# A decoder layer on one core: rotated expert loop, reordered attention junction, earlier row numbers

### What does this kernel compute?

```python
x = x + _L0_attn_ref(_layernorm(x), weight_qkv, weight_proj)
x = x + _L0_xattn_ref(_layernorm(x), ctx_1024, mask, Wq, Wk, Wv, Wo)
x = x + _L0_ffn_ref(_layernorm(x), gate, w0, w1, wo)

def _L0_ffn_ref(x, gate_kernel, w0_kernel, w1_kernel, wo_kernel):
    top_k_weights, top_k_indices = jax.lax.top_k(x @ gate_kernel, 2)
    combine = softmax(top_k_weights) placed by one_hot(top_k_indices, 8)
    h0 = jnp.einsum('bsd,edm->bsem', x, w0_kernel)
    h1 = jnp.einsum('bsd,edm->bsem', x, w1_kernel)
    inter = jax.nn.silu(h0) * h1
    return jnp.einsum('bse,bsem,emd->bsd', combine, inter, wo_kernel)
```

### Which lines change?

In the first part the key products are made one step earlier, the order of `start` and its banks are changed, and the mask's bias is computed inside the tail and not behind the layer norm's statistics. In the second part SyncE reads the first two row numbers before it waits for the last scatters, ScalarE splits the first two experts' output weights ahead of the first tile with other waits, and two runs of small filler passes (`keep_busy`) are shorter. In the third part each tile's work on TensorE is cut into `begin` (first half of `hidden`) and `finish` (all else), and the loop's turn falls between the two. Its core:

```diff
@@ -809,11 +809,12 @@
     H0_BANKS, H1_BANKS, XT_BANK, IT_BANK, Y_BANK = ("q", "t"), ("s0", "s1"), "o0", "o1", "y0"
 
     MASK_AT = cm.last_step - 6
-    tail = {cm.last_step - 1: [("k", 0, 0)], cm.last_step: [("k", 0, 1)]}
+    tail = {cm.last_step - 2: [("k", 0, 0)], cm.last_step - 1: [("k", 0, 1)]}
     for i, s in enumerate((1, 1, 2, 2, 3, 4, 5, 5)):
         tail.setdefault(cm.last_step + s, []).append(("m", 0, i))
-    start = [("v", 0, 0), ("v", 0, 1)] + [("vw", 0, g) for g in range(3)] + \
-            [("xt", 0, c) for c in range(HC)] + [("vw", 0, g) for g in range(3, NG)]
+    start = [("v", 0, 0), ("v", 0, 1)] + [("vw", 0, g) for g in range(5)] + \
+            [("xt", 0, c) for c in range(HC)] + [("vw", 0, g) for g in range(5, NG)]
+    START_BANKS = ("t", "o0", "o1", "y1", "q", "t", "s0", "s1", "o0", "o1", "y1", "s0")
 
     def fills_at(p, t, part):
 
@@ -900,7 +901,7 @@
     for i in range(NM):
         use_fill(("m", 0, i), ("s0", "s1", "q"), i)
     for i, name in enumerate(start):
-        use_fill(name, ("t", "o0", "o1", "y1", "q", "s0", "s1"), i)
+        use_fill(name, START_BANKS, i)
     for p, t in SLOTS:
         if p < PAIRS:
             for j in range(2):
@@ -1006,14 +1007,20 @@
             sp.wait_ge(y_done, NT)
 
             sp.wait_ge(x_stored, 16 * GL)
+            for g, (_, n) in enumerate(GROUPS[:GL]):
+                sp.wait_ge(scattered[g], 16 * 2 * n)
             sp.wait_ge(table_ready, 2)
-            for g, (_, n) in enumerate(GROUPS):
-                sp.wait_ge(scattered[g], 16 * 2 * n)
+
+            def row_at(q, j):
+                return sp.value_load(row_of[0:1, bass.ds(count(q, j), 1)], min_val=0, max_val=EMPTY)
+
+            first_rows = [row_at(None, j) for j in range(2)]
+            sp.wait_ge(scattered[GL], 16 * 2 * GROUPS[GL][1])
 
             def load_rows(q, j):
 
                 wait_added(sp, q, j, 1 - ROWBUFS)
-                at = sp.value_load(row_of[0:1, bass.ds(count(q, j), 1)], min_val=0, max_val=EMPTY)
+                at = first_rows[j] if q is None and j < len(first_rows) else row_at(q, j)
                 sp.dma_start(rows[:, j % ROWBUFS, :], slots[bass.ds(at, P), :]).then_inc(rows_loaded[j % ROWBUFS], 16)
                 if q is None and j == ROWBUFS - 1:
                     for e in (E - 2, E - 1):
@@ -1260,14 +1267,18 @@
             def split_we_hi(*of):
                 for e in of:
                     if e == 0:
+                        act.wait_ge(we_loaded, 16 * (E - 2))
+                        act.wait_ge(scattered[GL - 1], 16 * 2 * GROUPS[GL - 1][1])
+                    if e == 2:
                         act.wait_ge(x_stored, 16 * len(GROUPS))
-                        act.wait_ge(we_loaded, 16 * (E - 2))
                     if e == E - 2:
                         act.wait_ge(we_last_loaded, 16 * 2)
                     act.activation(We_hi[:, e, :, :], We_lo[:, e, 0:WE_CHUNKS, :].bitcast(F32), ACT.Copy)\
                         .then_inc(we_hi, 1)
                     act.activation(We_hi_last[:, e, :], We_lo[:, e, WE_CHUNKS, :].bitcast(F32), ACT.Copy)\
                         .then_inc(we_hi, 1)
+
+            split_we_hi(0, 1)
 
             def run(q, j):
                 if j == 0 and q is None:
@@ -1279,7 +1290,7 @@
                 if q is not None or j < LAST:
                     copy_hi(q, j + 1)
                 if q is None and j < PEEL:
-                    split_we_hi(*((0, 1), (2, 3), (4,), (5,), (6,), (7,), ())[j])
+                    split_we_hi(*((2,), (3,), (4,), (5,), (6,), (7,), ())[j])
                     if j in (2, 3):
                         split_hi(*range(2 * (E - 4 + j), 2 * (E - 3 + j)))
 
@@ -1522,13 +1533,13 @@
                     dve.tensor_copy(keep[:], keep_u8[:]).then_inc(mask_ready, 1)
                     dve.wait_ge(mask_ready, 1)
                     dve.tensor_tensor(ctxT[:], ctxT[:], keep[:], ALU.mult).then_inc(ctx_masked, 1)
+                    dve.tensor_scalar(bias[:], keep[:], -1.0, -NEG, ALU.add, ALU.mult).then_inc(mask_ready, 1)
                 for name in tail.get(s, []):
                     low(name)
 
             cm.attention_vector(dve, tail_lows)
             layer_norm_stats(0)
             mean_and_variance(0)
-            dve.tensor_scalar(bias[:], keep[:], -1.0, -NEG, ALU.add, ALU.mult).then_inc(mask_ready, 1)
             normalize(0)
             for name in start:
                 low(name)
@@ -1811,12 +1822,12 @@
                     if t < 3 and earlier_tile(p, t, 1):
                         transposes(*earlier_tile(p, t, 1))
                     if (p, t) == (PAIRS, 1):
-                        keep_busy(pe, bank[IT_BANK][:, 0:P], ident[:], 16)
+                        keep_busy(pe, bank[IT_BANK][:, 0:P], ident[:], 14)
                     for name in fills_at(p, t, 1):
                         fill(name)
                     if t == 3:
                         transposes(*earlier_tile(p, t, 1))
-            keep_busy(pe, bank[IT_BANK][:, 0:P], ident[:], 44)
+            keep_busy(pe, bank[IT_BANK][:, 0:P], ident[:], 40)
 
             def xt(q, j):
                 n = j // ROWBUFS + 1
@@ -1875,28 +1886,42 @@
                     held[q is None, j] = expert(q, j)
                 return held[q is None, j]
 
-            def run(q, j):
+            def begin(q, j):
+
                 e = held_expert(q, j)
                 pe.wait_ge(xt_lo, count(q, j, 1))
                 wait(pe, inter_done, q, j, -1)
-                if j <= PEEL:
+                if q is None and j <= PEEL:
                     pe.wait_ge(w_lo, min(2 * (j + 1), 2 * E))
                 hidden(q, j, e, 0, H0_BANKS, h0_full)
+
+            def finish(q, j):
+
+                e = held_expert(q, j)
                 if q is not None or j > 0:
                     before = held_expert(q, j - 1)
-                if q is not None or j > 0:
                     it(q, j - 1)
                 hidden(q, j, e, 1, H1_BANKS, h1_full)
-                if j + 1 < PEEL or PEEL <= j < PEEL + UNROLL - 1 or TILES - UNROLL <= j < LAST:
+                if q is not None or j < LAST:
                     held_expert(q, j + 1)
-                if q is not None or j < LAST:
                     xt(q, j + 1)
                 if 0 < j <= E:
                     pe.wait_ge(we_lo, 2 * j)
                 if q is not None or j > 0:
                     outputs_of(q, j - 1, before)
 
-            all_tiles(pe, run)
+            begin(None, 0)
+            for j in range(PEEL):
+                finish(None, j)
+                begin(None, j + 1)
+            with pe.Fori(0, (TILES - PEEL - UNROLL) // UNROLL) as q:
+                for j in range(PEEL, PEEL + UNROLL):
+                    finish(q, j)
+                    begin(q, j + 1)
+            for j in range(TILES - UNROLL, TILES):
+                finish(None, j)
+                if j < LAST:
+                    begin(None, j + 1)
             it(None, LAST)
             outputs_of(None, LAST, held_expert(None, LAST))
```

### What did one profiled run look like?

One profiled execution on the slowest core, in us unless ns is written; L12 is line 12 of the kernel. 1 busy time (PEld: TensorE's weight loads), 2 busy tenths in 40 slices (PEclk: granted clock), 3 DMA queues, 4 the chain that ended last, 5 costly groups with the idle time before them and its releaser, 6 DMA issues.

```text
span 888.6 us, 16550 instructions
## 1 busy us (share of the span) xinstructions
PE 841.7 (95%) x5545; PEld 740.9 (83%) x5546; DVE 562.0 (63%) x1618; ACT 460.7 (52%) x1226; POOL 292.6 (33%) x413
## 2 busy tenths in 40 slices
PE   7899999999999999999888999999778999999995
PEld 7788888888888988888767889888777888888884
DVE  5667656665565655556468888988767844444442
ACT  4776666666566665666434444463446632232321
POOL 1333323332223322333102131442574952322322
PEclk9999999999999999999999999999989999999998
DMA  9000999000000000003000000014656233332332
GB/s 325 7 2 10 314 314 248 1 1 1 1 1 1 26 1 1 1 1 96 1 25 1 1 24 1 28 46 164 227 191 202 43 57 50 53 54 48 53 54 30
DMA packets 46019, 60.15 MB, mean 68 GB/s; under 512 B 2816, under 2 KB 37760, under 8 KB 45824
## 3 DMA queue, kind: packets, MB, share of 16 engines
q1 hardware_dynamic: 38208, 47.83, 17.6%
q0 software_dynamic: 7744, 11.44, 7.0%
HBM read 30.65 MB, written 28.61 MB: 67 GB/s over the span
## 4 chain that ended last, share of the span: by engine, by line
PE 78%; DVE 10%; ACT 4%; DMA 2%; POOL 2%; issue 2%; POOLq 0%; SPq 0%; ACTq 0%
PE bank_o L47 5%; PE bank_t L495 4%; PE bank_o L48 4%; PE bank_o L49 4%; PE bank_y L47 4%; PE bank_q L47 4%; PE bank_y L48 4%; PE bank_y L49 4%; PE bank_q L48 4%; PE bank_q L49 4%; PE bank_s L47 4%; PE bank_s L48 4%; PE bank_s L49 4%; PE bank_s L487 3%; PE bank_o L41 2%
## 5 line engine op out<-in xcount | busy, mean ns | idle before, releaser
L289 POOL TENSOR_TENSOR a_prob<-a_prob,a_rinv 128x128 f32<-128x128 f32 (+1 forms) x256 | 124.2, 506 | 297.1 <-DVE a_rinv L382 295.0
L357 DVE TENSOR_TENSOR a_pT_lo<-bank_t,a_pT_hi 128x384 fp32r<-128x384 f32 x128 | 70.5, 551 | 101.7 <-ACT a_pT_hi L305 101.7
L305 ACT ACTIVATE a_pT_hi<-bank_t 128x384 fp32r<-128x384 f32 x128 | 62.9, 491 | 105.0 <-PE bank_t L495 105.0
L318 ACT ACTIVATE a_prob<-a_masked,a_negmax 128x128 f32<-128x128 f32 (+1 forms) x256 | 114.9, 461 | 0.0
L1155 POOL DMA_INDIRECT out_dram<-b_y,b_rows x39 | 63.3, 1624 | 114.8 <-DVE b_y L1610 110.5
L415 DVE CUSTOM_DVE_ANT_0 a_masked<-bank_s,a_causal 128x128 f32<-128x128 f32 (+1 forms) x256 | 80.2, 351 | 7.5 <-PE bank_s L49 7.5
L1288 ACT ACTIVATE b_interT_hi<-bank_o 128x512 fp32r<-128x512 f32 x39 | 23.4, 600 | 106.6 <-PE bank_o L1844 106.6
L357 DVE TENSOR_TENSOR a_oT_lo<-bank_o,a_oT_hi 128x512 fp32r<-128x512 f32 x64 | 44.3, 692 | 49.0 <-ACT a_oT_hi L305 49.0
L47 PE MATMUL bank_y<-a_WprojT_hi,a_oT_hi 128*128 128x256 f32 x256 | 72.6, 283 | 0.6 <-DVE a_oT_lo L357 0.6
L48 PE MATMUL bank_y<-a_WprojT_lo,a_oT_hi 128*128 128x256 f32 x256 | 72.2, 282 | 0.0
L49 PE MATMUL bank_y<-a_WprojT_hi,a_oT_lo 128*128 128x256 f32 x256 | 72.2, 282 | 0.0
(11 more groups left out here) (364 smaller groups left out, 2576.6 us busy)
## 6 DMA issues: line engine op xcount, KB each, us to landing
slots<-a_nobody SPq DMA_DIRECT2D x1, 16641.0 KB, 64.2
b_W<-in_L_ffn_w_kernel_dram SPq DMA_DIRECT2D x16, 512.0 KB, 6.6
b_rows<-slots SPq DMA_DIRECT2D x39, 129.0 KB, 2.1
b_We_lo<-in_L_ffn_wo_kernel_dram SPq DMA_DIRECT2D x8, 512.0 KB, 8.3
a_stage<-n_L_attn_weight_qkv_dram SPq DMA_DIRECT2D x5, 512.0 KB, 8.0
x_WqT<-in_L_xattn_Wq_dram SPq DMA_DIRECT2D x1, 2048.0 KB, 8.3
b_wo<-in_L_xattn_Wo_dram SPq DMA_DIRECT2D x1, 2048.0 KB, 8.5
x_WqT<-_L_attn_weight_proj_dram SPq DMA_DIRECT2D x3, 512.0 KB, 11.8
```

The lines of the kernel that those rows point to most:

```text
L289: pool.tensor_tensor(prob[:, u % 3, a:b], prob[:, u % 3, a:b], rinv[:, u % 4, i:i + 1].to_broadcast([P, b - a]), ALU.mult)\
L305: act.activation(dst.hi, src, ACT.Copy).then_inc(half[n], 1)
L318: act.activation(prob[:, u % 3, a:b], masked[:, u % 2, a:b], ACT.Exp, scale=-1.0, bias=negmax[:, u % 4, i:i + 1], accum_out=rowsum[:, u % ...
L357: dve.tensor_tensor(dst.lo, src, dst.hi.bitcast(F32), ALU.subtract).then_inc(free[n], 1)
```

### What were the times without the change?

| what | us |
|---|---|
| median of 3 runs (lowest to highest) | 891.77 (890.66 to 891.93) |
| the profiled execution: its own time | 890.38 |
| its span in the profile | 888.6 |
| TensorE (PE) busy | 841.7 (95%) |
| VectorE (DVE) busy | 562.0 (63%) |
| ScalarE (ACT) busy | 460.7 (52%) |
| GpSimd (POOL) busy | 292.6 (33%) |

### What was predicted before the run?

The prediction took PE, 95% busy, as the bound, so the change gains what it takes from PE's idle time. Terms of 5.5, 2.5 and 0.5 us sum to 8.5 us, giving 883.3 us, range 880.0 to 888.0 us.

### Faster or slower?

About level: a run takes 0.39% less time than it did.

| kernel | median, us | lowest to highest | ratio to before, 95% interval |
|---|---|---|---|
| before | 891.63 | 890.01 to 891.93 | |
| the whole change | 888.64 | 887.02 to 889.65 | 0.9961 [0.9948, 0.9974] |

What follows compares the result with a forecast made beforehand.

Steps and rivals of the forecast that it cites:

- The junction: Between the attentions: shorter PE waits for keys, values and last folded values, less something lost to ScalarE and VectorE; 5.5 us gain.
- The start of the experts: Ahead of the first expert tile: rows asked for a little earlier, against GpSimd's earlier splits meeting VectorE's; 0.5 us gain.
- nearly cancel: At the expert stage's start: earlier row requests and VectorE's W splits slowed beside GpSimd almost offset, leaving 0.5 us gain.
- its worst case: Two W splits slowed 1.7 us, first tile late, turn gaps half a microsecond wider, earlier junction swallowed: about 893 us.
- the sum: Whole kernel: gains of 5.5 us between the attentions, 2.5 us in the expert loop, 0.5 us at its start; 8.5 us.
- The loop: Expert loop: PE idles 3.8 us over seven turns; rotated, the turn runs while six passes are queued; 2.5 us gain.
- two register reads in a row instead of one: At the expert loop's turn: two register loads ahead of the next work, so part of the 3.8 us gap may remain.

### Why was the prediction wrong?

The main cause of the measured 3.0 us: reordering the junction of the attentions gains about 5.8 us, and the start of the expert stage gives back 2.8 us of it. With the first part of the change alone, the junction's, the kernel took 885.33 us, against 891.12 us of before beside it; the whole change took 888.64 us. With the junction's part and the changed start of the experts, and the loop as before, it took 887.75 us.

The junction was forecast at 5.5 us, and that held. The three waits of PE, 2.2 us for the keys, 2.6 us for the values and 1.5 us for the last folded values, shrank to 0.9 us in all. In the two profiled executions the first scores stand 5.4 us earlier (462.23 to 456.83 us), and the last rank product, which numbers the tokens of the last routing group, 5.75 us (663.84 to 658.09 us), so the cross-attention passed the gain on.

The start of the experts was forecast as a gain of 0.5 us, by the step that earlier rows of the first tile and slower splits of W, the weights of the hidden passes, "nearly cancel". This step failed; the start cost 2.8 us by the beginning of the third tile (counted from the last rank product, 27.10 us against 24.33 us). Three things go into it:

- The earlier rows were worth nothing. VectorE's six splits of W ended at 677.02 us before the change (670.12 us plus 6.90 us) and its work on the first tile's rows began at 677.19 us, behind ScalarE's copy of them. However early the rows came, VectorE would have begun on them 0.17 us sooner at most. That was to be read from the trace of before.
- GpSimd's early splits of the output weights slowed VectorE's splits of W, as the prediction feared with 1.7 us for its worst case: from 6.90 to 8.51 us, 1.6 us, and the first tile started 1.35 us later. With GpSimd's splits put back late, VectorE's took 6.90 us again. The early splits gave 1.1 us back one tile later (4.98 us from the second tile to the third, against 6.11 us with them late), where the output passes no longer wait for them. The Trainium skill, "SBUF — State Buffer", section "SBUF: two separate sides", says that a VectorE operation with two inputs from SBUF and a GpSimd operation that reads SBUF contend for one shared pair of ports, and that whichever starts first has the pair for its whole instruction. The trace agrees: of VectorE's splits the one that began during GpSimd's first split took 2.82 us, and the other five 1.22 us each.
- The clock was not in the sum at all, and it is the largest term: 2.5 us. PE idled for 3.9 us ahead of the first tile, where it was 1.0 us before and 1.4 us with the junction's part alone. Against the junction's part alone the idle time grew at both ends: it ended 1.6 us later by VectorE's slower splits, and it began 0.9 us sooner because the run of filler passes was shorter and the rows were there. The granted clock over PE's next 5.2 us was 0.50, the 1.2 GHz level, and twelve passes came 0.43 us apart, not 0.23 us. With 15 filler products put into that idle time, and all else left, the passes ran at full clock and the second tile started 2.5 us sooner. Putting back the four products that the change took off would not have filled that time: by the 3.51 us of the 15, four take about 0.9 us. With GpSimd's splits late the idle time was 1.9 us and the clock still fell. With rows and fillers as before too, in the kernel with the junction's part alone, the idle time was 1.4 us and the clock held.

The loop was forecast to gain 2.5 us, because the turn would run behind six queued passes. This step failed too: PE's gaps came to 4.4 us in 8 places, where they had been 3.8 us in 7, and the stretch from tile 8 to tile 34 (of 0 to 38) took 131.8 us against 131.5 us. The prediction had named the reason, two register reads in a row instead of one, and mis-sized it: at the loop's exit, without a jump back, two reads outlast six passes of 0.23 us by 0.28 us, and with the jump the gap is about 0.6 us, as large as it was behind shorter passes with one read. With the reads moved apart, each behind passes of its own, the gap at the turn was gone, 1.4 us of gaps were left in six places elsewhere, and the same stretch took 130.0 us. So the rotation as such is sound, and the two reads in a row ate it up. With the rotation undone and all else kept the time was 887.75 us, 0.9969 [0.9955, 0.9984] of before, and with the reads moved apart 886.73 us, 0.9947 [0.9929, 0.9965]. By their intervals neither can be told from the whole change; what the loop gains and loses is read from the traces.

What stays open is about 1 us at the end of the expert stage, between tiles 34 and 38 in the profiled execution of the whole change, of which a wait of 0.39 us for rows and a gap of 0.28 us at the loop's exit are seen in the trace; what causes the rest is not known. With 15 filler products added ahead of the first tile, the code of the loop's end being the same, these four tiles took 19.95 us, against 20.74 us in the whole change and 19.76 us before, so most of it need not come with the change. The profiled executions lie 1.7 us apart, the medians 3.0 us, so single traces are good for terms of the sum, and not for its last microsecond.

### What carries over to other kernels?

Before an input is made to arrive earlier, look in the trace for what the consumer waits for last; if that is another engine, the earlier input only lengthens an idle time, and on PE an idle time can cost more than its length: here 3.9 us of it were followed by twelve passes at the lower clock, which cost 2.5 us more. Filler passes belong to the wait that they bridge: whoever moves either end has to size them again, from the trace. A loop's turn can hide behind queued passes, but what follows it on the same engine ahead of its next pass, here two register reads, has to hide in the same time, so count it in and spread it.

### What was not expected of the hardware?

An idle time of PE of 1.41 us ahead of the first expert tile left the clock up in the kernel with the junction's part alone. One of 1.91 us, in the whole change with GpSimd's splits of the output weights put back late, was followed by passes 0.43 us apart. They began only about 1 us after PE had started again at full speed: the drop can come late, in the middle of work. Each of the two is one profiled execution.

Two reads of a number from SBUF into PE's registers outlast six passes of 0.23 us by 0.28 us at the loop's exit and by 0.39 us at its entry, with no jump back among them. With the jump back it is 0.54 to 0.65 us, about 0.3 us more. The Trainium skill, "Advanced Engine Details and Errata", section "Control Flow Timing", gives about 108 ns for a compare-and-branch. What the gap grew by here is about three times that, with the loop's register arithmetic and whatever the jump brings along in it, and no run here divides it further.

GpSimd and VectorE held each other up in turn. When both began a split at 668.92 us, VectorE's took its usual 1.22 us and GpSimd's 2.89 us, where its next split of the same size took 1.83 us; VectorE's split after it, begun at 670.06 us, took 2.82 us.
